# Turning the inverse row sums of an attention kernel on VectorE and GpSimd instead of TensorE

## What was changed

The two TensorE turns of a chunk's inverses and ScalarE's copy of them are gone. GpSimd's five small steps stay (`keep_inverse`; the spreading copy goes). One slot after the inversion, VectorE reads the eight guarded inverses with a broadcast and transposes them in 32x32 blocks (`turn_inverse`, it waits for GpSimd's last step). In the same slot GpSimd starts 16 copies of 32 partitions x 64 elements, which put each block on its head's partitions (`place_inverse`); each copy is waited for before the next. `normalise` waits for the sixteenth.

```diff
...
 ITEMS_OF_GROUP = ITEMS // GROUPS
 PAIR_Q = 2 * P
 RING = 3
+QUADRANTS = P // HEAD
 EPS = 1e-5
 SCALE = float(HIDDEN) ** -0.5
...
 PIECES = 4
 PIECE = TILES // PIECES
 SLOT_SUM = CHUNK + 3
-SLOT_INVERSE = SLOT_SUM + PIECES - 1
-SLOT_NORM = SLOT_INVERSE + 1
+SLOT_INVERSE = CHUNK + 2
+SLOT_NORM = SLOT_SUM + PIECES
...
         row_sum = sb("row_sum", [P, 2, CHUNK])
         inverse = sb("inverse", [P, 2, CHUNK])
         guard = sb("guard", [P, 2, CHUNK])
-        inverse_wide = sb("inverse_wide", [P, 2, GROUP, HEAD])
-        inverse_turned = sb("inverse_turned", [P, PAIR_Q])
+        inverse_blocks = sb("inverse_blocks", [P, 2, GROUP, HEAD])
+        inverse_turned = sb("inverse_turned", [P, 2, P])
         probs_turned = sb("probs_turned", [P, PT_RING, TILES, P])
         values = sb("values", [P, TILES, HIDDEN])
         out_turned = sb("out_turned", [P, GROUPS, TOKENS])
...
         pv_ready = sem("pv_ready")
         out_moved = sem("out_moved")
         inverse_filled = sem("inverse_filled")
-        inverse_moved = sem("inverse_moved")
+        inverse_placed = sem("inverse_placed")
         inverse_ready = sem("inverse_ready")
         guard_step = sem("guard_step")
-        wide_ready = sem("wide_ready")
+        guarded = sem("guarded")
         res_ready = sem("res_ready")
         stats_step = sem("stats_step")
         stats_ready = sem("stats_ready")
...
                                             start=(k == 0), stop=(k == GROUPS - 1))
                 return last
-            def turn_inverse(fr, c, off):
-                pe.wait_ge(wide_ready, fr.count(CHUNKS, CHUNKS * off + c + 1))
-                for q in range(2):
-                    last = nc.tensor.transpose(ps_out[:, PAIR_Q + P * q:PAIR_Q + P * (q + 1)],
-                                               inverse_wide[:, q].rearrange("p h d -> p (h d)"), ident[:])
-                last.then_inc(inverse_filled, 1)
             def scores(fr, n):
                 g, h, qt = item_of(n)
                 group = fr.count(GROUPS, g + 1)
...
                         item, off = before(n, SLOT_SUM + piece)
                         if item % CHUNK == 0 and fr.has(off) and (fr.cur or off == -1) and item < ITEMS:
                             weighted_sum(fr, item // CHUNK, off, piece)
-                            if piece == PIECES - 1:
-                                turn_inverse(fr, item // CHUNK, off)
                     shared_turns(fr, n, 1)
                     item, off = before(n, 2)
                     if fr.has(off) and (fr.cur or off == -1):
...
                                      ps_shared[:, 0:HIDDEN].rearrange("p (k c) -> p k c", k=KT), ACT.Copy)\
                     .then_inc(shared_drained, 1)
-            def move_inverse(fr, c, off):
-                act.wait_ge(inverse_filled, fr.count(CHUNKS, CHUNKS * off + c + 1))
-                nc.scalar.activation(inverse_turned[:], ps_out[:, PAIR_Q:2 * PAIR_Q], ACT.Copy).then_inc(inverse_moved, 1)
             def exponentials(fr, n):
                 c = n // CHUNK
                 act.wait_ge(shifted_ready, fr.count(ITEMS, n + 1))
                 if n % CHUNK == 0:
-                    wait(act, wide_ready, fr.count(CHUNKS, c - 1))
+                    wait(act, guarded, fr.count(CHUNKS, c - 1))
                 col = n % CHUNK
                 nc.scalar.activation(probs[:, n % RING, :], probs[:, n % RING, :], ACT.Exp,
                                      bias=neg_max[:, c % 2, col:col + 1], scale=-1.0,
...
                         move_turned(fr, item, off)
                     if fr.cur:
                         exponentials(fr, n)
-                    item, off = before(n, SLOT_INVERSE)
-                    if item % CHUNK == 0 and fr.has(off) and (fr.cur or off == -1):
-                        move_inverse(fr, item // CHUNK, off)
                     for kind, index, off in fr.turns_at(n, 1):
                         if kind == "P":
                             split_hi(fr, index, off)
...
                     dve.wait_ge(adj_loaded[c], fr.count(16, 16))
                 if n % CHUNK == 0:
-                    wait(dve, wide_ready, fr.count(CHUNKS, c - 1))
+                    wait(dve, guarded, fr.count(CHUNKS, c - 1))
                 dve.wait_ge(scores_ready, fr.count(ITEMS, n + 1))
                 wait(dve, turned_b, fr.count(ITEMS, n + 1 - RING))
...
             def invert(fr, c, off):
                 dve.wait_ge(probs_ready, fr.count(ITEMS, ITEMS * off + CHUNK * (c + 1)))
-                wait(dve, wide_ready, fr.count(CHUNKS, CHUNKS * off + c - 1))
+                wait(dve, guarded, fr.count(CHUNKS, CHUNKS * off + c - 1))
                 nc.vector.reciprocal(inverse[:, c % 2, :], row_sum[:, c % 2, :]).then_inc(inverse_ready, 1)
+            def turn_inverse(fr, c, off):
+                dve.wait_ge(guarded, fr.count(CHUNKS, CHUNKS * off + c + 1))
+                wait(dve, inverse_placed, fr.count(CHUNKS, CHUNKS * off + c) * (GROUP * QUADRANTS))
+                nc.vector.transpose(inverse_blocks[:].rearrange("p q h d -> p (q h) d"),
+                                    guard[:, 1, :].rearrange("p (h q) -> p q h", q=2).unsqueeze(3)
+                                    .broadcast_to([P, 2, GROUP, HEAD])).then_inc(inverse_filled, 1)
             def move_values(fr, t):
                 if t == 0:
...
             def normalise(fr, c, off):
                 g, q0 = c // CHUNKS_OF_GROUP, PAIR_Q * (c % CHUNKS_OF_GROUP)
                 dve.wait_ge(pv_ready, fr.count(CHUNKS, CHUNKS * off + c + 1))
-                dve.wait_ge(inverse_moved, fr.count(CHUNKS, CHUNKS * off + c + 1))
-                nc.vector.tensor_tensor(out_turned[:, g, q0:q0 + PAIR_Q], ps_out[:, 0:PAIR_Q], inverse_turned[:],
+                dve.wait_ge(inverse_placed, fr.count(CHUNKS, CHUNKS * off + c + 1) * (GROUP * QUADRANTS))
+                nc.vector.tensor_tensor(out_turned[:, g, q0:q0 + PAIR_Q], ps_out[:, 0:PAIR_Q],
+                                        inverse_turned[:].rearrange("p q t -> p (q t)"),
                                         ALU.mult).then_inc(out_moved, 1)
             def residual(fr, t, off):
...
                     item, off = before(n, CHUNK + 1)
                     if n % CHUNK == 1 and fr.has(off) and (fr.cur or off == -1):
                         invert(fr, item // CHUNK, off)
+                    item, off = before(n, SLOT_INVERSE)
+                    if item % CHUNK == 0 and fr.has(off) and (fr.cur or off == -1):
+                        turn_inverse(fr, item // CHUNK, off)
                     if fr.f == -1:
                         for kind, index, off in fr.turns_at(n, 1):
...
         @block.gpsimd
         def _(pool):
-            GUARD_STEPS = 5
-            def widen(fr, c, off):
+            GUARD_STEPS = 4
+            def keep_inverse(fr, c, off):
                 base = fr.count(CHUNKS, CHUNKS * off + c) * GUARD_STEPS
                 ones, keep = guard[:, 0, :], guard[:, 1, :]
                 pool.wait_ge(inverse_ready, fr.count(CHUNKS, CHUNKS * off + c + 1))
+                settle(pool, fr, pool_settled)
+                wait(pool, inverse_filled, fr.count(CHUNKS, CHUNKS * off + c))
                 settle(pool, fr, pool_settled)
                 nc.gpsimd.tensor_scalar(ones, row_sum[:, c % 2, :], float(TOKENS), -1.0, ALU.is_equal, ALU.mult)\
                     .then_inc(guard_step, 1)
...
                 settle(pool, fr, pool_settled)
                 nc.gpsimd.tensor_scalar(ones, keep, 1.0, None, ALU.add).then_inc(guard_step, 1)
                 pool.wait_ge(guard_step, base + 4)
-                nc.gpsimd.tensor_tensor(keep, ones, inverse[:, c % 2, :], ALU.mult).then_inc(guard_step, 1)
-                pool.wait_ge(guard_step, base + 5)
-                wait(pool, inverse_filled, fr.count(CHUNKS, CHUNKS * off + c))
+                nc.gpsimd.tensor_tensor(keep, ones, inverse[:, c % 2, :], ALU.mult).then_inc(guarded, 1)
+            def place_inverse(fr, c, off):
+                pool.wait_ge(inverse_filled, fr.count(CHUNKS, CHUNKS * off + c + 1))
                 settle(pool, fr, pool_settled)
-                nc.gpsimd.tensor_copy(inverse_wide[:],
-                                      keep.rearrange("p (h q) -> p q h", q=2).unsqueeze(3)
-                                      .broadcast_to([P, 2, GROUP, HEAD])).then_inc(wide_ready, 1)
+                wait(pool, out_moved, fr.count(CHUNKS, CHUNKS * off + c))
+                settle(pool, fr, pool_settled)
+                base = fr.count(CHUNKS, CHUNKS * off + c) * (GROUP * QUADRANTS)
+                for n in range(GROUP * QUADRANTS):
+                    a, h = divmod(n, GROUP)
+                    nc.gpsimd.tensor_copy(inverse_turned[HEAD * h:HEAD * (h + 1), :, HEAD * a:HEAD * (a + 1)],
+                                          inverse_blocks[HEAD * a:HEAD * (a + 1), :, h, :]).then_inc(inverse_placed, 1)
+                    pool.wait_ge(inverse_placed, base + n + 1)
```

(6 more changed lines are left out.)

## The program it belongs to

```python
q = (x @ Wq.T).reshape(b, n, 12, 32); k = (x @ Wk.T).reshape(b, n, 12, 32)
v = (x @ Wv.T + bv).reshape(b, n, 12, 32)
scores = einsum('bqhd,bkhd->bhqk', q, k) * 384 ** -0.5 + bias      # bias: 2 * adj, then adj
scores = where(row_is_all_zero, -inf, scores)
p = nan_to_num(softmax(scores, axis=-1))
out = einsum('bhqk,bkhd->bqhd', p, v).reshape(b, n, 384) @ Wo.T + bo
x = layernorm(x + out)
```

## Baseline

| what | value |
| --- | --- |
| time, median of 3 runs (lowest, highest) | 4134.36 us (4133.84, 4136.85) |
| span of the profiled execution | 4134.1 us |
| TensorE matmul (PE) busy | 4064.5 us, 98% |
| VectorE (DVE) busy | 3279.0 us, 79% |
| ScalarE (ACT) busy | 2962.9 us, 72% |
| GpSimd (POOL) busy | 857.9 us, 21% |
| chain that ended last, by engine | PE 97%, ACT 1%, issue 1%, DVE 1% |

### One profiled run, no edit

One profiled execution on the slowest core, in us unless ns is written; L12 is line 12 of the kernel. 1 busy time (PEld: TensorE's weight loads), 2 busy tenths in 40 slices (PEclk: granted clock), 3 DMA queues, 4 the chain that ended last, 5 costly groups with the idle time before them and its releaser, 6 DMA issues.

```text
span 4134.1 us, 91629 instructions
## 1 busy us (share of the span) xinstructions
PE 4064.5 (98%) x31104; PEld 2701.2 (65%) x31104; DVE 3279.0 (79%) x5636; ACT 2962.9 (72%) x5313; POOL 857.9 (21%) x1873
## 2 busy tenths in 40 slices
PE   6999999999999999999999999999999999999998
PEld 3666666666666666666666666666666666666665
DVE  3787878878788787887878888787887888878786
ACT  3776867767677676867768677686776867768675
POOL 1122122221122212222211222121222122211222
PEclk8999999999999999999999999999999999999999
DMA  4332333424234242333423333243332334323331
GB/s 127 85 111 74 105 93 105 120 68 110 81 103 120 69 113 81 102 112 83 119 68 102 105 91 111 74 113 95 94 109 72 107 95 108 110 74 99 94 78 37
DMA packets 268419, 394.55 MB, mean 95 GB/s; under 512 B 61200, under 2 KB 147344, under 8 KB 267920
## 3 DMA queue, kind: packets, MB, share of 16 engines
q1 hardware_dynamic: 259216, 362.07, 32.7%
q0 software_dynamic: 8704, 26.22, 1.8%
HBM read 161.56 MB, written 25.17 MB: 45 GB/s over the span
## 4 chain that ended last, share of the span: by engine, by line
PE 97%; ACT 1%; issue 1%; DVE 1%; SPq 0%; DMA 0%; POOL 0%; DVEq 0%; ACTq 0%; POOLq 0%
PE ps_turn L531 34%; PE ps_out L552 19%; PE ps_scores L519 17%; PE ps_shared L462 12%; PE ps_shared L494 6%; PE ps_shared L482 6%; PE ps_out L503 2%; PE ps_shared L472 1%; SPq L326 0%; ACT probs L631 0%; DMA x_in<-in_x 0%; DVE probs_turned L710 0%; ACT x_turned L614 0%; DMA w_even<-in_weights 0%; ACT probs_turned L640 0%
## 5 line engine op out<-in xcount | busy, mean ns | idle before, releaser
L687 DVE CUSTOM_DVE_ANT_0 probs<-ps_scores,adj_sb,factors 128x1024 f32<-128x1024 f32 x1536 | 1966.7, 1280 | 145.8 <-PE ps_scores L519 116.3
L631 ACT ACTIVATE probs<-probs,neg_max 128x1024 f32<-128x1024 f32 x1536 | 1760.0, 1146 | 116.8 <-DVE neg_max L687 113.4
L531 PEld LDWEIGHTS ps_turn<-ident,probs 128*128 128x128 f32 x12288 | 1385.6, 141 | 537.9 <-issue 378.1
L531 PE MATMUL ps_turn<-ident,probs 128*128 128x128 f32 x12288 | 1628.7, 275 | 9.1 <-ACT probs_turned L640 3.8
L640 ACT ACTIVATE probs_turned<-ps_turn 128x512 f32<-128x512 f32 x1536 | 917.7, 597 | 856.3 <-PE ps_turn L531 840.7
L710 DVE COPY probs_turned<-ps_turn 128x512 f32<-128x512 f32 x1536 | 1055.1, 687 | 463.4 <-PE ps_turn L531 448.5
L519 PE MATMUL ps_scores<-k_stack,q_stack 128*128 128x512 f32 x3072 | 1201.4, 472 | 18.9 <-issue 10.6
L552 PE MATMUL ps_out<-probs_turned,values 128*32 128x256 f32 x12288 | 821.6, 385 | 0.8 <-ACT probs_turned L640 0.8
L519 PEld LDWEIGHTS ps_scores<-k_stack,q_stack 128*128 128x128 f32 x3072 | 498.9, 191 | 166.7 <-issue 81.0
L552 PEld LDWEIGHTS ps_out<-probs_turned,values 128*32 128x32 f32 x12288 | 321.2, 109 | 412.2 <-issue 247.0
L333 POOL TENSOR_TENSOR part_lo<-part_lo,part_hi 128x512 f32<-128x512 f32 x188 | 241.8, 1286 | 1446.4 <-ACT part_hi L610 1274.5
(11 more groups left out here) (39 smaller groups left out, 1603.3 us busy)
## 6 DMA issues: line engine op xcount, KB each, us to landing
adj_sb<-in_adj SPq DMA_DIRECT2D x64, 1024.0 KB, 5.2
k_stack<-part_hi SPq DMA_DIRECT2D x768, 64.0 KB, 2.0
k_stack<-part_lo SPq DMA_DIRECT2D x768, 64.0 KB, 2.0
q_stack<-part_hi SPq DMA_DIRECT2D x760, 64.0 KB, 2.0
q_stack<-part_lo SPq DMA_DIRECT2D x760, 64.0 KB, 2.0
out<-res POOLq DMA_DIRECT2D x126, 192.0 KB, 2.5
x_in<-out SPq DMA_DIRECT2D x66, 192.0 KB, 3.4
x_in<-in_x SPq DMA_DIRECT2D x64, 192.0 KB, 3.3
```

The costliest lines, as they stand in the source:

```text
L531: last = nc.tensor.transpose(ps_turn[:, half, P * k:P * (k + 1)], probs[:, n % RING, HALF * half + P * k:HALF * half + P * (k + 1)], ident[:])
L631: nc.scalar.activation(probs[:, n % RING, :], probs[:, n % RING, :], ACT.Exp, bias=neg_max[:, c % 2, col:col + 1], scale=-1.0, accum_out=r ...
L687: nc.vector.tensor_tensor_reduce(out=probs[:, n % RING, :], in0=ps_scores[:, n % 2, :], in1=adj_sb[:, qt, :], scale=consts[:, fr.odd, 0:1] ...
```

## Timing with the edit

Run time went up by 3.9%.

The kernel after takes 4295.94 us (median of 4 runs, 4294.24 to 4299.11), the one before, beside it, 4134.19 us: a ratio of 1.039, 95% interval 1.0375 to 1.0404. It is 161.8 us slower, and lies 131 us above the upper end of the predicted range.

The account below looks back on a forecast made before the run. TensorE was taken to bound the kernel (busy 98% of the span, 97% of the chain). Turns removed gain 65 us, layernorm waits behind GpSimd's copies lose 45 to 60 us: net gain about 20 us, 4115 us, range 4070 to 4165 us.

Parts of the forecast that it names:

- a transpose of an estimated 0.4 us a chunk: On VectorE, 79% busy: each chunk of 21.5 us gains a 0.4 us transpose, which VectorE was said to bear.
- 0.44 us for one of GpSimd's 16 copies: On GpSimd: 7 us for a chunk's 16 copies, nearly three slots in which it does nothing else.
- its own way to a slower kernel: GpSimd copies of 0.5 us or more: held 8 us, loss up 35 to 40 us; slower by over 0.2%: chance 0.30.
- VectorE's layernorm wait for `deviation`: GpSimd makes the deviation after its copies; VectorE waits some 4.7 us for one tile of a frame, 3 us for another.
- a loss of 45 to 60 us: TensorE loses about 2.8 and 1 us a frame, 16 frames: 60 us at most, 45 where VectorE catches up sooner.
- about two us ahead: TensorE's lead, so VectorE's waits of 4.7 and 3 us cost it only about 2.8 and 1 us.
- The turns off TensorE: 384 turns removed, priced between 133 ns (dense turns) and 219 ns (their group) each: 51 to 84 us, 65 taken.

## Review

### Why the prediction was wrong

Forecast was a gain of about 20 us, to 4115 us, in a range of 4070 to 4165 us; the kernel took 4295.94 us, 162 us more than before.

**What failed: the transpose on VectorE.** The prediction gave VectorE a transpose of an estimated 0.4 us a chunk and held that it "can bear it", at no cost to the time. The instruction was sized well; the trace has 443 ns. What failed is that the transpose's wait stood in the sum at nothing. The change asks for GpSimd's cleared inverses one slot after the inversion, where TensorE asked for them five slots after it, and makes VectorE wait for them, in whose program the copy of turned probabilities follows that TensorE needs next. This wait is the main cause of the slowdown: with the transpose reading VectorE's own inverses, so that it no longer waits for GpSimd, and all else kept, the kernel took 4163.3 us, 133 us less. The trace shows 94 such waits in 192 chunks, 179.6 us in all. They come where GpSimd's program has a subtraction of 1.28 us just ahead of the five small steps that clear the inverses, in two of a frame's twelve chunks with a bias of 1.0 us behind it; where the subtraction stands in the very slot of the inversion, GpSimd first waits for ScalarE, and VectorE waits 3 us. With the five steps moved ahead of the subtraction in that slot, and nothing left out, the waits fell to 80.5 us and the time to 4195.3 us. An average load (VectorE 79%, GpSimd 21% busy) could not show this; the order of GpSimd's own program, which stood in the kernel, could.

**What held in kind but was mis-sized: the copies and the layernorm.** The prediction had 0.44 us for one of GpSimd's 16 copies and 7 us for a chunk; it was 0.39 and 6.3 us. So its own way to a slower kernel, copies of 0.5 us or more and a time near 4165 us, did not come about. It had VectorE's layernorm wait for `deviation`, which GpSimd makes after the copies: 4.7 us for one tile of a frame and 3 us for another, 123 us in 16 frames. In the trace the first waited at most 3.9 us, the second some 1.0 us, and over the kernel it is 74.6 us in 54 waits. The prediction let about half of its waits pass, a loss of 45 to 60 us, because it took TensorE to run about two us ahead. TensorE passed over less: in one chunk VectorE was 4.76 us late, 3.94 us of wait and 0.82 us by which the layernorm itself was longer, and TensorE idle for 3.27 us. That longer layernorm was not in the forecast either: 15 of them, all beside a subtraction on GpSimd that the late `deviation` had brought there, took 1.29 to 1.44 us in place of 0.47, some 13 us in all. With one copy in place of the 16, so that the blocks are not placed, both effects were all but gone and the kernel took 74.6 us less, and 72.5 us less where the transpose already read VectorE's own inverses. By the profiles of that second pair TensorE's idle time differs by 51.7 us and its busy time by 24.3 us. So the idle time fell inside the forecast's 45 to 60 us, but by luck, from waits taken too long and a lead taken too large; TensorE's longer busy time was not in the forecast.

**What was mis-sized: the gain.** The turns off TensorE were to bring 51 to 84 us, 65 taken. With both waits gone, by the same two edits, which leave out the clearing of rows and the placing of blocks and so only price the turns, the kernel took 4090.8 us against 4135.4 us before: 44.5 us for 384 turns, 116 ns each, below even the 133 ns of the turns that follow one another closely. The busy time of their group, 84 us, overlapped its neighbours; it was no price. TensorE's busy time fell by 45.4 us and its idle time stayed (69.6 and 70.5 us), so ScalarE's copy, which went too, brought nothing that can be seen beside it.

The sum, in the forecast's terms: the turns gave 44.5 us where 65 was taken, the copies with the layernorm behind them took 72.5 us where 45 to 60 was taken, and the transpose's wait, taken at nothing, took 132.7 us. That makes the kernel some 160 us slower. Counted on TensorE alone, against the kernel before: its idle time grew by 137 us (from 69.6 to 206.2), the clock took 61 us, the turns gave back 44.5 us. That is 153 of the 160.2 us by which the profiled spans differ; the other 7 us are not traced.

### What to carry to other kernels

When work moves to an engine with room, do not only add its duration to that engine's load: write down what it waits for, how many slots after the producer it asks, and what stands ahead of the producer in its engine's program; the worst chunk decides, not the mean. Moving a wait from an engine that asks late to one that asks early can cost more than the work removed, as everything behind that wait in program order is late as well. And price a removed instruction that overlaps its neighbours by the steps of a dense stretch or less, not by its group's busy time: here 116 ns a turn, against 133 ns in a dense stretch and 219 ns by its group.

### What the runs showed of the hardware

The price of waits was far from linear. Moving GpSimd's five steps ahead of the subtraction took away 32 waits of about 3.1 us on VectorE, 99.1 us in all, and brought 100.6 us. The 62 waits of about 1.3 us that remained, 80.5 us in all, were worth 32 us, if all that the kernel without any wait of the transpose has beyond this one is theirs. By the profiles, the first step took 68.1 us off TensorE's idle time and 32.0 us off its busy time, the second 15.9 and 12.7 us. So what differs most is how much of a wait reaches TensorE: 68.1 of 99.1 us against 15.9 of 80.5 us. As an estimate from these sums, TensorE lost about 1 us less than each wait lasted in both groups ((99.1 - 68.1) / 32 and (80.5 - 15.9) / 62), as if it were that far ahead; a wait of 1.3 us then nearly vanishes. The clock (mean 0.981 with the long waits, 0.987 without) bears on the busy time, the smaller part of both steps; its share was not taken apart by a run of its own.

VectorE's transpose of 128x256 float32 with an input broadcast over 32 columns took 443 ns, about as long as a plain copy of that size on GpSimd (0.40 us). It turns blocks of 32x32, and the rest, bringing 16 blocks to other partitions, held GpSimd for 6.3 us. The Trainium skill's page "VectorE: DVE Perf Modes", section "The three transpose paths", says the same of the shape: this path gives separate 32x32 blocks and no full 128x128 transpose. Here the trace puts a price on that difference, the 6.3 us of GpSimd for a chunk.

VectorE was slowed where it met GpSimd: a layernorm step of 128x384 float32 on VectorE took 0.47 us alone and 1.29 us or more in all 15 cases beside a subtraction of 128x512 on GpSimd. In the case shown it ended at 2226.02, 0.2 us after the subtraction. No run here takes apart what the two share.
